# A square root on ScalarE for the first layer norm, and unused products on TensorE at both ends of an eight-core graph kernel

## The diff under test

The first layer norm's inverse root is now made from a ScalarE square root, a VectorE reciprocal and one Newton correction. TensorE runs 72 unused transposes before its first unit, 12 before unit 4, and four runs of unused 128-column float16 products behind the aggregation (64, 68, 40 and 40). One more load of the second block is whole; the first row of `WHOLE_LOADS` concerns the block that is whole in any case. The running sum of probabilities (`SUM`) moves two slots forward, and most steps move.

```diff
-WHOLE_LOADS = ((4, 5, 6), (0, 3, 5, 6), (3, 5), ...
+WHOLE_LOADS = ((0, 3, 4, 6), (0, 1, 3, 5, 6), (3, 5), ...
 STEP = {
-    "h turned": -11, "hT": -6, "reset part": 7, "candidate's argument": 7, "candidate": 10, ...
+    "h turned": -9, "hT": -4, "reset part": 2, "candidate's argument": 6, "candidate": 4, ...
 LAST_STEP = {
-    "msg product": 5, "in product": 20, "gru turned": 28, "keys turned": 42, "keys high": 33, ...
+    "msg product": 9, "in product": 17, "gru turned": 25, "keys turned": 32, "keys high": 37, ...
+EARLY_FILL, FILL_AFTER = (72, 12), (4,)
+LATE_FILL = ((18, 64), (27, 68), (52, 40), (65, 40))
-ADD, EXP, SUM, LOW, WEIGH = 1, 6, 8, 6, 14
+ADD, EXP, SUM, LOW, WEIGH = 1, 6, 6, 6, 14
...
-        nc.scalar.activation(first_use[:, :], ones[:, :], ACT.Relu)
+        nc.scalar.activation(first_use[:, :], ones[:, :], ACT.Sqrt)
         def h0_whole(m):
+            act.wait_ge(s_va0, m + 1)
+            nc.scalar.activation(ln_y[:, slice(*GROUPS[m])], ln_va[:, slice(*GROUPS[m])], ACT.Sqrt).then_inc(s_root0, 1)
             act.wait_ge(s_ln, m + 1)
...
-            link(nc.vector.tensor_scalar(ln_va[:, group], mv[:, group, 1], LN_EPS, None, ALU.add))
-            rsqrt(ln_y[:, group], ln_va[:, group], ln_t[:, group])
-            link(nc.vector.tensor_scalar(ln_scale[:, group], ln_y[:, group], H_SCALE * A_SCALE, None, ALU.mult))
+            nc.vector.tensor_scalar(ln_va[:, t0:t1], mv[:, t0:t1, 1], LN_EPS, None, ALU.add).then_inc(s_va0, 1)
+        def scales0(m):
+            t0, t1 = GROUPS[m]
+            y, t, a, scale = ln_y[:, t0:t1], ln_t[:, t0:t1], ln_va[:, t0:t1], ln_scale[:, t0:t1]
+            dve.wait_ge(s_root0, m + 1)
+            link(nc.vector.reciprocal(y, y))
+            nc.vector.scalar_tensor_tensor(out=t, in0=y, scalar=-0.5, in1=y, op0=ALU.mult, op1=ALU.mult).then_inc(dve_seq, 1)
+            seq[0] += 1
+            nc.vector.tensor_scalar(scale, y, H_SCALE * A_SCALE, None, ALU.mult).then_inc(s_scaled0, 1)
+            dve.wait_ge(dve_seq, seq[0])
+            link(nc.vector.tensor_tensor(t, t, a, ALU.mult))
+            dve.wait_ge(s_scaled0, m + 1)
+            link(nc.vector.scalar_tensor_tensor(out=scale, in0=t, scalar=1.5, in1=scale, op0=ALU.add, op1=ALU.mult))
...
+        def keep_busy_early(n):
+            for _ in range(n):
+                turn(OUT[:, 0:P], ident[:, :])
+        def keep_busy_late(n):
+            pe.wait_ge(s_aggT, NB)
+            for _ in range(n):
+                nc.tensor.matmul(DEN[:, P:2 * P], lhsT=q_hi[:, 0:P], rhs=q_hi[:, 0:P], start=False, stop=False,
+                                 skip_group_check=True)
         pe.wait_ge(s_id, 3)
+        keep_busy_early(EARLY_FILL[0])
         for s in range(LAST + 1):
+            if s in FILL_AFTER:
+                keep_busy_early(EARLY_FILL[1 + FILL_AFTER.index(s)])
+            for offset, n in LATE_FILL:
+                if s == UNITS + offset:
+                    keep_busy_late(n)
```

More of the change, by code:

```diff
@@ L28 @@
 GROUPS = ((0, 4), (4, 12), (12, 32))
-WHOLE_LOADS = ((4, 5, 6), (0, 3, 5, 6), (3, 5), (3, 5), (3, 5), (3, 5), (3, 5), (3, 5, 6))
+WHOLE_LOADS = ((0, 3, 4, 6), (0, 1, 3, 5, 6), (3, 5), (3, 5), (3, 5), (3, 5), (3, 5), (3, 5, 6))
 LN_EPS, EPS, NEG = 1e-5, 1e-7, 1e9
@@ L39 @@
 STEP = {
[L40 to L44, removed]
+    "sums taken": 0, "h turned": -9, "msg product": 0, "hT": -4, "msgT": 1, "r, z and hn products": 2,
@@ L45 @@
+    "r, z and hn": 4, "in product": 4, "reset part": 2, "kept part": 8, "candidate's argument": 6, "candidate": 4,
+    "gate": 8, "gru turned": 9, "residual": 9, "norms": 14, "values high": 31, "keys turned": 15, "keys high": 17,
+    "keys low": 12, "values low": 32, "norms kept": 20, "h parts": -1, "centred": 12, "candidate's part": 8,
+    "statistics": 9, "aggregated": 9, "means": 9, "inverse": 12, "inverse's end": 14, "lengths": 15, "values": 28,
 }
 QUERY_STEP = {
-    "h1 normalised": 22, "queries turned": 23, "queries high": 25, "queries low": 25,
+    "h1 normalised": 23, "queries turned": 24, "queries high": 24, "queries low": 25,
@@ L48 @@
 }
 PRE_STEP = {
[L50 to L54, removed]
+    "sums taken": 4, "h turned": -4, "msg product": 2, "hT": -2, "msgT": 11, "r, z and hn products": 6,
@@ L55 @@
+    "r, z and hn": 12, "in product": 8, "reset part": 9, "kept part": 9, "candidate's argument": 9, "candidate": 12,
+    "gate": 11, "gru turned": 11, "residual": 13, "norms": 19, "values high": 41, "keys turned": 22, "keys high": 19,
+    "keys low": 21, "values low": 39, "norms kept": 35, "h parts": 2, "centred": 17, "candidate's part": 10,
+    "statistics": 13, "aggregated": 13, "means": 15, "inverse": 18, "inverse's end": 25, "lengths": 27, "values": 36,
 }
 LAST_STEP = {
-    "sums taken": 4, "h turned": -4, "msg product": 5, "hT": 1, "msgT": 11, "r, z and hn products": 11,
@@ L58 @@
[L58 to L62, removed]
-}
+    "sums taken": 4, "h turned": -4, "msg product": 9, "hT": 1, "msgT": 11, "r, z and hn products": 14,
@@ new lines @@
+    "r, z and hn": 15, "in product": 17, "reset part": 14, "kept part": 14, "candidate's argument": 14,
+    "candidate": 20, "gate": 19, "gru turned": 25, "residual": 20, "norms": 29, "values high": 43, "keys turned": 32,
+    "keys high": 37, "keys low": 37, "values low": 43, "norms kept": 39, "h parts": 14, "centred": 27,
+    "candidate's part": 19, "statistics": 20, "aggregated": 20, "means": 20, "inverse": 27, "inverse's end": 38,
+    "lengths": 39, "values": 39,
+}
+EARLY_FILL, FILL_AFTER = (72, 12), (4,)
@@ L224, in build_program @@
     s_const = sem("small_constants_ready")
+    s_stats0 = sem("x_statistics_ready")
+    s_va0 = sem("x_variances_ready")
+    s_root0 = sem("x_deviations_ready")
+    s_scaled0 = sem("x_roots_scaled")
     s_ln = sem("h0_scales_ready")
@@ L603, in link, with statistics0, variances0 @@
             dve.wait_ge(dve_seq, seq[0])
[L605 to L624, removed]
+        def statistics0(t0, t1):
+            for m in range(len(GROUPS)):
+                if t0 <= GROUPS[m][0] < t1:
+                    dve.wait_ge(s_x[m], 16)
             for t in range(t0, t1):
                 last = nc.vector.bn_stats(stats[:, t, :], xs[:, t, :])
-            link(last)
+            last.then_inc(s_stats0, t1 - t0)
+        def variances0(m):
+            t0, t1 = GROUPS[m]
+            dve.wait_ge(s_stats0, t1)
             for t in range(t0, t1):
@@ L630, in layer_norm0 @@
             link(last)
-            link(nc.vector.tensor_scalar(ln_va[:, group], mv[:, group, 1], LN_EPS, None, ALU.add))
-            rsqrt(ln_y[:, group], ln_va[:, group], ln_t[:, group])
-            link(nc.vector.tensor_scalar(ln_scale[:, group], ln_y[:, group], H_SCALE * A_SCALE, None, ALU.mult))
-            nc.vector.scalar_tensor_tensor(out=ln_shift[:, group], in0=mv[:, group, 0], scalar=-1.0,
-                                           in1=ln_scale[:, group], op0=ALU.mult, op1=ALU.mult).then_inc(s_ln, 1)
+            nc.vector.tensor_scalar(ln_va[:, t0:t1], mv[:, t0:t1, 1], LN_EPS, None, ALU.add).then_inc(s_va0, 1)
+        def scales0(m):
+            t0, t1 = GROUPS[m]
+            y, t, a, scale = ln_y[:, t0:t1], ln_t[:, t0:t1], ln_va[:, t0:t1], ln_scale[:, t0:t1]
[8 more added lines that the diff above has]
+            link(nc.vector.scalar_tensor_tensor(out=scale, in0=t, scalar=1.5, in1=scale, op0=ALU.add, op1=ALU.mult))
+            nc.vector.scalar_tensor_tensor(out=ln_shift[:, t0:t1], in0=mv[:, t0:t1, 0], scalar=-1.0,
+                                           in1=scale, op0=ALU.mult, op1=ALU.mult).then_inc(s_ln, 1)
         def constants():
@@ L851, in probs_low @@
                                     ALU.subtract).then_inc(s_pl, 1)
-        layer_norm0(0)
+        statistics0(0, 4)
+        variances0(0)
+        scales0(0)
         constants()
         own_max(1)
-        layer_norm0(1)
-        layer_norm0(2)
+        statistics0(4, 12)
+        variances0(1)
+        scales0(1)
+        statistics0(12, 32)
+        variances0(2)
+        scales0(2)
         for n in range(2, NPC):
```

## What the kernel has to compute

```
h = relu(layernorm(x))                     # x: 4096 x 128, no learned scale
agg = adj @ h                              # adj: 4096 x 4096
msg = relu(agg @ W_msg.T + b_msg)
r, z = sigmoid(...msg, h...); n = tanh(i_n + r * h_n)
x1 = x + (1 - z) * n + z * h               # a GRU cell
h1 = relu(layernorm(x1))
cos = beta * (h1 @ h1.T) / (|h1| |h1|.T + 1e-7)
out = x1 + softmax(cos + (1 - adj) * -1e9) @ h1
```

## Where the time went without the edit

| item | value |
|---|---|
| time, median of 3 | 341.3 us |
| profiled execution: time, span | 342.35 us, 340.7 us (core 4) |
| spans of the 8 cores | 336.9 to 340.7 us |
| TensorE matmul busy | 303.5 us (89%) |
| VectorE busy | 284.4 us (83%) |
| ScalarE busy | 209.9 us (62%) |
| TensorE's waits over 5 us | 11.1 us for `mask_ring` (first load), 5.5 us for `h` |
| granted clock in 40 slices | `9979`, then 9 in each until `555` in the last three |

### One profiled run, no edit

The page is one execution under the profiler, slowest core; times in us unless marked ns, Lnnn a source line. Parts: engine busy times, 40 slices in busy tenths (PEclk is TensorE's granted clock), DMA queues, the critical chain, the costliest instruction groups (busy, mean ns, idle before and its releaser), DMA issues.

```text
span 340.7 us, 5942 instructions; the slowest of 8 cores (336.9 to 340.7 us)
## 1 busy us (share of the span) xinstructions
PE 303.5 (89%) x1507; PEld 166.2 (49%) x1507; DVE 284.4 (83%) x612; ACT 209.9 (62%) x393; POOL 1.2 (0%) x9
## 2 busy tenths in 40 slices
PE   0648999999999999999999999999999999995563
PEld 0213444554455444554454545554455688773433
DVE  3578999879688998899889988998889988879742
ACT  1133936369747974977587865778478747365430
POOL 1000000000000000000000000000000000000000
PEclk9979999999999999999999999999999999999555
DMA  6999799969955999289939994999579961200001
GB/s 137 269 324 328 279 298 280 318 212 295 310 214 145 321 321 322 96 296 300 334 131 312 293 319 149 287 291 335 200 250 305 321 237 18 108 3 1 2 0 38
DMA packets 11125, 76.65 MB, mean 225 GB/s; under 512 B 1488, under 2 KB 1488, under 8 KB 2000
## 3 DMA queue, kind: packets, MB, share of 16 engines
q1 hardware_dynamic: 10800, 76.22, 69.9%
q10 hardware_dynamic: 288, 0.00, 0.0%
HBM read 75.96 MB, written 0.26 MB: 224 GB/s over the span
## 4 chain that ended last, share of the span: by engine, by line
PE 73%; DVE 12%; issue 6%; DMA 6%; ACT 2%; DVEq 1%; SPq 0%; ACTq 0%
PE ps L1004 22%; PE ps L1014 11%; PE ps L1007 8%; PE ps L1009 8%; PE ps L1008 8%; DMA xs<-x_nodes 6%; PE ps L973 4%; DVE split_lo L650 2%; PE ps L1102 2%; PE ps L1087 2%; PE ps L1089 2%; PE ps L1088 2%; PE ps L1105 2%; PE ps L1104 2%; DVE stats L626 1%
## 5 line engine op out<-in xcount | busy, mean ns | idle before, releaser
L650 DVE SCALAR_TENSOR_TENSOR split_lo<-adj_ring,split_hi 128x1024 f16<-128x1024 f32 x78 | 93.2, 1219 | 1.7 <-ACT split_hi L459 1.7
L1004 PE MATMUL ps<-adj_ring,h 128*128 128x512 f32 (+1 forms) x208 | 84.6, 544 | 1.2 <-ACT h L448 1.2
L459 ACT ACTIVATE split_hi<-adj_ring 128x1024 f16<-128x1024 f32 x78 | 78.6, 1044 | 4.8 <-DMA adj_ring<-adj_t 4.7
L1007 PE MATMUL ps<-split_hi,h_hi 128*128 128x512 f16 (+1 forms) x176 | 62.4, 355 | 0.0
L1009 PE MATMUL ps<-split_hi,h_lo 128*128 128x512 f16 (+1 forms) x176 | 62.4, 355 | 0.0
L1008 PE MATMUL ps<-split_lo,h_hi 128*128 128x512 f16 (+1 forms) x176 | 62.4, 355 | 0.0
L1004 PEld LDWEIGHTS ps<-adj_ring,h 128*128 128x128 f32 x208 | 38.4, 190 | 32.3 <-issue 29.3
L544 ACT ACTIVATE p_hi<-p,p_bias 128x512 f16<-128x512 f32 x32 | 23.0, 718 | 31.1 <-DVE p L835 31.1
L1102 PE MATMUL ps<-xs,p_hi 128*128 128x128 f16 x128 | 25.5, 232 | 3.8 <-DVE p_lo L850 3.8
L835 DVE SCALAR_TENSOR_TENSOR p<-ps,keys_part_of_logits,mask_ring 128x512 f32<-128x512 f32 x32 | 23.9, 747 | 5.2 <-PE ps L1089 4.8
L448 ACT ACTIVATE h<-xs,ln_shift,ln_scale 128x128 f32<-128x128 f32 x32 | 12.6, 482 | 22.7 <-DVE ln_shift L634 22.7
(11 more groups left out here) (115 smaller groups left out, 410.8 us busy)
## 6 DMA issues: line engine op xcount, KB each, us to landing
adj_ring<-adj_t SPq DMA_DIRECT2D x62, 1024.0 KB, 10.4
mask_ring<-adj_t SPq DMA_DIRECT2D x8, 1024.0 KB, 7.9
xs<-x_nodes SPq DMA_DIRECT2D x1, 1280.0 KB, 18.8
xs<-x_nodes SPq DMA_DIRECT2D x1, 512.0 KB, 12.4
wT<-weights_t SPq DMA_DIRECT2D x1, 448.0 KB, 27.5
xs<-x_nodes SPq DMA_DIRECT2D x1, 256.0 KB, 3.3
out_nodes<-x_rest SPq DMA_DIRECT2D x1, 256.0 KB, 3.0
bias<-biases ACTq DMA_DIRECT2D x1, 3.5 KB, 3.5
```

The source lines that it names most:

```text
L459: nc.scalar.activation(split_hi[:, split_buffer(n), :], piece(n), ACT.Copy, scale=A_SCALE).then_inc(s_hi, 1)
L650: nc.vector.scalar_tensor_tensor(out=split_lo[:, split_buffer(n), :], in0=piece(n), scalar=A_SCALE, in1=split_hi[:, split_buffer(n), :], o ...
L1004: last = nc.tensor.matmul(sums, lhsT=h0[:, j, :], rhs=piece(n)[:, part], start=j == 0, stop=j == NT - 1)
L1007: nc.tensor.matmul(sums, lhsT=h0_hi[:, j, :], rhs=hi, start=j == 0, stop=False)
```

## A guess before measuring

TensorE was taken as the limit from about 32 to 310 us, waiting at both ends. Sum: 341.3 - 1.5 (chain) + 0.9 (load) - 5.3 (clock) + 0.8 (overrun) - 0.6 (places) = 335.6 us, range 331.5 to 340.0.

## Measured

Change in run time: -1.3%.

The kernel after the change took 337.0 us (median of 4 runs, 335.83 to 338.36) beside 341.1 us before: a ratio of 0.987, 95% interval 0.985 to 0.989. It was measured once more later, beside other runs of the kernel before: 335.5 us (335.12 to 335.78) beside 342.5 us, a ratio of 0.979, interval 0.977 to 0.981. So the change is worth 4 to 7 us, and the two intervals do not meet.

What follows compares the result with a forecast made beforehand.

Steps and rivals of the forecast that it cites:

- the first layer norm's shorter chain: Start, third group's variances to first relu: 13 dependent VectorE steps become seven, 3.7 us becomes 2.2 us, 1.5 us saved.
- the added whole load: Four units go from three float16 products (0.65 us) to float32 ones (0.88 us): 0.9 us lost.
- the clock in the tail: From 320 to 335 us, 10.6 us of TensorE work halves if unused products hold 2.4 GHz: 5.3 us saved.
- unused products that overrun their waits: Tail: two long runs of 3.5 and 3.7 us against waits of like length; 0.8 us given back.
- the new places: Last block's steps issued at new places: 0.6 us saved, a guess.
- The early transposes: Start: they add little, since TensorE waits for h anyway and the float32 instructions behind already take 0.44 us each.
- The other side: Tail: clock falls before first long run, 212 late products cost 23 us against 15 us of waits: about 349 us.

## Afterwards

### Why the prediction was right, and where it was not

The prediction was 335.6 us, a ratio of 0.983 to the 341.3 us before. Measured were 337.0 us (0.987) at first and 335.5 us (0.979) when measured again, on either side of it, and the direction was right. The sum was built of five terms: the first layer norm's shorter chain, the added whole load, the clock in the tail, unused products that overrun their waits, and the new places (the slots in which the steps of the last block are issued). They did not all come out as put.

**The main cause: the clock in the tail, held by unused products that fill TensorE's waits.** Before, TensorE waited 3.8, 3.4 and 2.2 us on VectorE behind 310 us, and its granted clock fell from full (2.4 GHz) to half (1.2 GHz) at 312 to 315.5 us, depending on the core; on five of the eight cores it came back for 3.4 to 7 us, on three it did not. After, it stays full up to the last 2.3 us at most. With this alone put into the kernel before (60 to 64 unused products in each of the two longest waits and 40 in a third), the time was 339.3 us, ratio 0.992, and the tail (from the last aggregation product to the end) fell from 39.3 to 35.8 us on average over the cores. With it alone taken out of the kernel after, the tail rose from 35.0 to 37.8 us and the time to 339.6 us. The prediction had the mechanism and the sign.

**The size of that term was off.** The prediction said that 10.6 us of TensorE work in the tail, nearly all of it on the path, would halve, 5.3 us, less 0.8 us for unused products that overrun their waits: 4.5 us net. Measured are 3.5 us with the places of before and 2.8 us with the new ones. The work was on the path before: from 320 to 335 us the chain that ended last on core 4 is 10.7 us TensorE. The failed step is that the path would stay there when the work gets shorter. Behind 310 us TensorE has 13.7 us of that chain before (8.6 us on cores 0 and 1, whose clock came back), but 1.9 us once unused products fill the waits of the same kernel, and 2.2 us after: at full clock the chain of the tail runs over VectorE and ScalarE instead, as on the slowest core after (start us, us, what):

```profile
322.71 0.17 DVE ln_y L780
...
322.98 0.17 DVE ln_t L776
323.25 0.17 DVE ln_t L778
...
323.62 0.12 DVE k_lo L811
...
326.91 0.76 DVE p L843
...
327.82 0.35 ACT p_hi L552
```

Faster products there end in waits for low parts that VectorE makes (`k_lo` and `p_lo`), of 0.8 and 0.2 us on core 4 after. The prediction also took these numbers from core 4, where the clock never came back; the tail's whole gain was 4.7 us on cores 4 to 7 and 3.9 us on cores 0 to 3.

**The new places were worth more than the 0.6 us guessed.** Without the late products, the tail of the new places is 37.8 us against 39.3: 1.5 us, or 1.1 us against only the cores where the clock came back before. With them, it is 35.0 against 35.8: 0.8 us. The two parts overlap, so tail gains of places and clock are not to be added: 1.5 and 3.5 us make 4.3 together. In the steady stretch, from block 0's first copied sums to the last aggregation product, TensorE's waits for the gated output (`gT`) went from 2.7 to 1.3 us where the added whole load alone was split again. Which of the moved steps does what was not tried.

**The start's 1.5 us was right, and the median could still hide it.** For the chain from the variances to the first relu the prediction said 2.2 against 3.7 us; the traces have 2.17 against 3.68. With the old root put back into the kernel after, block 0 ended 28.0 us behind the landing of x on all eight cores, against 26.4 where the clock does not disturb it. But the prediction put the clock at nothing there, because the products behind the wait already ran at full clock in the one core that it read. On some cores they do not: on the slowest core after, the clock fell behind waits of 1.98 and 1.95 us and was at half for 6.8 us of the first 36, and block 0 ended 28.1 us behind the landing. With 40 more unused transposes, where the first of these waits was, the profiled clock stayed full and all eight cores had 26.4 us. That is the failed step here, and it is worth up to 1.7 us. It is the main reason why the slowest core of the profiled executions gained 5.2 us and not the 6.9 us that an undisturbed start would have given it. That it also explains all of the difference between 337.0 and 335.5 us was not shown, since x also lands between 15 and 20 us after its issue from core to core and run to run.

**The early transposes add little: right.** Without them the kernel took 335.2 us. With 40 more of them the clock was full all through the start on every core of the profiled execution, and the median time was 336.6 us; in that execution the landing of x on the slowest core sets the start.

**The added whole load was to cost 0.9 us, and cost nothing that shows in the steady stretch.** Split again (one execution), it left that stretch at 250.7 us, the same as after. TensorE's waits for `gT` then total 1.3 to 1.4 us instead of 0.5, which is the price of the products again. The likely reading is that the VectorE and ScalarE time that a whole load frees (two low parts of 1.22 us, two high parts of 1.04 us) comes back as shorter waits on a TensorE that looked saturated. The prediction priced the products and left out what they relieve. The tail was 0.3 us shorter with the load split; why is open.

**The other side**, that the clock falls all the same and unused products push the last tiles back to 349 us, did not come about with the change, though its price counted 212 late products where only 172 are issued. Something like it came where the products were put wrong: with the second of three runs of them behind the wait instead of in it, the kernel before took 345.3 us, 1.0% more than without them, and its tail 42.4 us.

So the errors partly offset each other, and that the total came out so near is in part luck. By phases, the start was to gain 1.5 us and did where the clock allowed it; the steady stretch was to lose 0.9 us and gained 0.35; the tail was to gain 5.1 us and gained 4.3.

### What to carry to other kernels

Where the granted clock drops behind waits of a few microseconds, unused products in those waits can be worth more than they cost, but only inside the wait: with one run of them one step later in the queue the kernel lost 1% here. Taking half off the work at half clock gave too much here (5.3 us for 2.8 to 3.5 measured), since the chain moves to the other engines; look at what they do at that time. Cut each core's trace into phases that begin at a landing or a release: the spread of landings between cores was 3 us here and hid a gain of 1.5 us that was the same on every undisturbed core.

### What the runs showed of the hardware

- The granted clock is at one of two levels. In the tail of the kernel before, 128-column float16 products start 0.107 us apart at 1.2 GHz (315.44, 315.55 us on core 4), and 0.055 to 0.056 us at 2.4 GHz (310.64, 310.69). The Trainium skill, in "TensorE: Matmul & The Clock Gate", section "Wait — 56ns, not 53.3ns?", states 106.7 ns cold and 55.6 ns warm for 128 columns; the trace agrees.
- Cores with the same program recover differently: in the profiled execution before, cores 0 to 3 have a clock of 0.83 on average from 300 to 330 us and tails of 38.8 to 39.1 us, cores 4 to 7 have 0.70 to 0.75 and 39.6 to 39.9 us. In other executions of this kernel mean clocks of 0.951 and 0.970 stand side by side on either half of the cores, so it is not the core's place on the chip that decides.
- An unused product that reads resident tiles and adds into a part of the accumulation memory that nothing reads holds the clock as well as a needed one: with 172 of them the slowest core had 1.00 from 300 to 330 us.
- Starting ScalarE with a square root moves a table load into the steady stretch: 1.28 us at 55.38 us on core 4, where the kernel before has only the one at 2.05 us. It costs nothing that shows, as the steady stretch was 250.7 to 250.8 us with it and 250.8 to 250.9 us with the old root. The three square roots and the relus between them needed no other load; the Trainium skill, in "ScalarE: Activation LUTs", section "Table sets: the hidden batching unit", says that cheap functions such as relu are in every table set, and this trace agrees.
